# Bias rows on all partitions, the condition's expert part as columns, last biases opened early, epsilon as a statistics triple

## The edit

`ROWS1`, `ones_f`, `key_terms` and `BEO` become 128 partitions tall; all but the first partition are cleared by GpSimd, and the products of a bias row run over 128 partitions. The load of the rows moves from SyncE's queue to ScalarE's, behind the clearing. The statistics get a third triple, of no data but with a sum of squares of 128 times epsilon, so the aggregate gives the variance with epsilon and the separate addition goes. The condition's part of the hidden blocks becomes seven one-column products, put between the fillers of the top-16 search; VectorE adds them to the hidden biases. The biases of the gate and of the experts are opened in the last norm, in other columns of their banks, and the gate's product moves behind the first expert.

```diff
-        ROWS1 = sb("ROWS1", [1, NROW * P + NE])
+        ROWS1 = sb("ROWS1", [P, NROW * P + NE])
-        ones_f = sb("ones_f", [1, P])
+        ones_f = sb("ones_f", [P, P])
-        key_terms = sb("key_terms", [1, CH, NC])
+        key_terms = sb("key_terms", [P, CH, NC])
-        BEO = sb("BEO", [1, NE, P])
-        stats = sb("stats", [P, 6])
-        var_eps = sb("var_eps", [P, 1])
+        BEO = sb("BEO", [P, NE, P])
+        stats = sb("stats", [P, 2, 9])
+        HB = sb("HB", [P, NHB])
...
+        def expert_out(e):
+            return bank(e, P, 2 * P)
+        gate2_out = bank(NE, P, 2 * P)
+        hidden_cond = bank(BRSUM, 2 * P, 2 * P + NHB)
...
-            sp.dma_start(ROWS1[:, :], rows).then_inc(loaded["rows"], 16)
...
             pool.memset(zero_b[:, :], 0.0).then_inc(zeros_ready, 1)
+            pool.memset(ROWS1[:, :], 0.0).then_inc(rows_cleared, 1)
...
-                pool.wait_ge(var_ready.sem, var_ready.count(p))
-                pool.tensor_tensor(rstd[:, :], var_eps[:, :], minus_half[:, :], ALU.pow).then_inc(rstd_done.sem, 1)
+                pool.wait_ge(aggr_done.sem, aggr_done.count(p))
+                pool.tensor_tensor(rstd[:, :], mean_var[:, 1:2], minus_half[:, :], ALU.pow).then_inc(rstd_done.sem, 1)
...
                     norm(p)
+                if p == 0:
+                    pool.memset(key_terms[:, :, :], 0.0)
+                    pool.memset(BEO[:, :, :], 0.0).then_inc(more_cleared, 1)
...
+            act.wait_ge(rows_cleared, 1)
+            act.dma_start(ROWS1[0:1, :], rows).then_inc(loaded["rows"], 16)
             act.wait_ge(loaded["first"], 16)
...
+                    if j == 0:
+                        act.wait_ge(hidden_cond_read, 1)
                     act.activation(HE[:, j, :], hidden_block(j), ACT.Silu,
-                                   bias=vcol(3, "hidden", j)).then_inc(hidden_ready, 1)
+                                   bias=HB[:, j:j + 1]).then_inc(hidden_ready, 1)
...
                 if p == PROTO_AT:
-                    for j in range(NHB - 1):
-                        if j == HID:
-                            pe.wait_ge(x_saved.sem, x_saved.count(p))
-                            pe.wait_ge(e2o_read, 1)
-                        hidden_part(j, 2, True, False)
+                    pe.matmul(gate2_out, ones_f[:, :], row(ROW[3, "gate2"]), start=True, stop=True)
+                    for e in range(NE):
+                        pe.matmul(expert_out(e), ones_f[:, :], BEO[:, e, :], start=True, stop=True)
                     pe.wait_ge(vw_last_read, 1)
-                    pe.matmul(bank(BQ, 0, 512), zero_b[:, :].broadcast_to([P, P]),
-                              zero_b[:, :].broadcast_to([P, 512]), start=True, stop=False)
-                    pe.matmul(router_logits, ones_f[:, :], router_bias, start=False, stop=False)
-                    hidden_part(NHB - 1, 2, False, False)
+                    pe.matmul(router_logits, ones_f[:, :], router_bias, start=True, stop=True)
+                    logits_part(2)
+            def hidden_cond_products(j0, j1):
+                for j in range(j0, j1):
+                    ins = pe.matmul(bank(BRSUM, 2 * P + j, 2 * P + j + 1), w(3, "hidden", (3 * j + 2) * P), cond,
+                                    start=True, stop=True)
+                if j1 == NHB:
+                    ins.then_inc(hidden_cond_done, 1)
...
                 pe.matmul(bank(BX, 0, NC), HT[:, :], QK3[:, :], start=True, stop=True).then_inc(ps_done, 1)
-                for j in range(NHB):
-                    hidden_part(j, 0, False, False)
-                pe.wait_ge(exp3_done, 1)
+                for j in range(NHB - 1):
+                    if j == HID:
+                        pe.wait_ge(e2o_read, 1)
+                    hidden_part(j, 0, j >= HID, False)
                 pe.wait_ge(pw_ready, 1)
                 pe.transpose(bank(BX, P, 2 * P, NC), PW[:, :], ident).then_inc(pwT_done, 1)
-                logits_part(0, False)
-                logits_part(2, False)
+                hidden_part(NHB - 1, 0, False, False)
+                logits_part(0)
                 pe.wait_ge(pwT_ready, 1)
...
-                pe.matmul(bank(BX, 0, P), ones_f[:, :], row(ROW[3, "gate2"]), start=True, stop=False)
-                pe.wait_ge(hidden_ready, 1)
-                pe.matmul(bank(BX, 0, P), HE[:, 0, :], w(3, "gate2"), start=False, stop=True).then_inc(gate2_done, 1)
                 for e in range(NE):
-                    pe.matmul(bank(e, 0, P), ones_f[:, :], BEO[0:1, e, :], start=True, stop=False)
                     for r in range(2):
                         pe.wait_ge(hidden_ready, 2 + 2 * e + r)
-                        ins = pe.matmul(bank(e, 0, P), HE[:, 1 + 2 * e + r, :], E2O[:, 2 * e + r, :], start=False,
-                                        stop=(r == 1))
+                        ins = pe.matmul(expert_out(e), HE[:, 1 + 2 * e + r, :], E2O[:, 2 * e + r, :], start=False,
+                                        stop=(r == 1), skip_group_check=True)
                     ins.then_inc(expert_done, 1)
+                    if e == 0:
+                        pe.wait_ge(hidden_ready, NE + 1)
+                        pe.matmul(gate2_out, HE[:, 0, :], w(3, "gate2"), start=False, stop=True,
+                                  skip_group_check=True).then_inc(gate2_done, 1)
...
                                 pe.wait_ge(steps[i].sem, steps[i].count(p, 2 * half))
                                 idle(IDLE["search"], BSET)
+                                if half in (2, 3) and 4 * (half - 2) + i < NHB:
+                                    hidden_cond_products(4 * (half - 2) + i, 4 * (half - 2) + i + 1)
...
+            dve.memset(stats[:, :, 6:8], 0.0)
+            for pair in range(2):
+                dve.memset(stats[:, pair, 8:9], P * EPS[2 * pair])
...
-                dve.bn_aggr(mean_var[:, :], stats[:, :]).then_inc(aggr_done.sem, 1)
-                dve.wait_ge(aggr_done.sem, aggr_done.count(p))
-                dve.tensor_scalar(var_eps[:, :], mean_var[:, 1:2], EPS[LAYER[p]], None,
-                                  ALU.add).then_inc(var_ready.sem, 1)
+                dve.bn_aggr(mean_var[:, :], of_layer).then_inc(aggr_done.sem, 1)
...
+            def read_hidden_cond():
+                dve.wait_ge(hidden_cond_done, 1)
+                dve.tensor_tensor(HB[:, :], hidden_cond, vcol(3, "hidden", 0, NHB), ALU.add).then_inc(hidden_cond_read, 1)
```

More of the change, by code:

```diff
@@ L306, in bank, with row @@
             return PS[0:rows, i, a:b]
-        def row(i, n=1):
-            return ROWS1[:, i * P:(i + n) * P]
+        def row(i, n=1, rows=P):
+            return ROWS1[0:rows, i * P:(i + n) * P]
         router_bias = ROWS1[:, NROW * P:]
@@ L316, in build @@
         zeros_ready = sem("zeros_ready")
+        rows_cleared = sem("rows_cleared")
+        more_cleared = sem("more_cleared")
         consts_ready = sem("consts_ready")
@@ L349, in build @@
         aggr_done = event("aggr_done", NORMED)
-        var_ready = event("var_ready", NORMED)
         rstd_done = event("rstd_done", NORMED)
@@ L411, in build @@
         router_tanh = sem("router_tanh")
+        hidden_cond_done = sem("hidden_cond_done")
+        hidden_cond_read = sem("hidden_cond_read")
         hidden_done = sem("hidden_done")
@@ L525, in fold_biases @@
                 if l == 2:
-                    m2 = row(ROW[2, "m2"])
+                    m2 = row(ROW[2, "m2"], 1, 1)
                     ins = pool.tensor_tensor(m2, m2, GATES[0:1, 2, GATE[2]["m2"], :], ALU.mult)
@@ L529, in fold_biases @@
                     n = NGATES[l]
-                    biases = row(ROW[l, "m2" if l == 0 else "so"], n).rearrange("p (r d) -> p r d", d=P)
+                    biases = row(ROW[l, "m2" if l == 0 else "so"], n, 1).rearrange("p (r d) -> p r d", d=P)
                     ins = pool.tensor_tensor(biases, biases, GATES[0:1, l, 0:n, :], ALU.mult)
@@ L650, in copy_qk @@
                     act.wait_ge(qk_done, qk_products(p))
-                    act.activation(key_terms[:, :, :], bank(n, 0, CH * NC, 1).rearrange("p (h k) -> p h k", h=CH),
+                    act.wait_ge(more_cleared, 1)
+                    act.activation(key_terms[0:1, :, :], bank(n, 0, CH * NC, 1).rearrange("p (h k) -> p h k", h=CH),
                                    ACT.Copy).then_inc(qk_ready, 1)
@@ L742, in experts @@
                 act.wait_ge(gate2_done, 1)
-                act.activation(TH[:, :], bank(BX, 0, P), ACT.Tanh, scale=0.5).then_inc(tanh_ready, 1)
+                act.activation(TH[:, :], gate2_out, ACT.Tanh, scale=0.5).then_inc(tanh_ready, 1)
             preload(ACT.Exp, -1)
@@ L1145, in hidden_part @@
             def hidden_part(j, part, start, stop):
-                wt = VWH[0:NC, j, :] if part == 1 else w(3, "hidden", (3 * j + part) * P)
-                src = (HT[:, :], PWT[0:NC, :], cond.broadcast_to([P, P]))[part]
-                return pe.matmul(hidden_block(j), wt, src, start=start, stop=stop)
```

(41 more changed lines are left out.)

## The program it belongs to

```python
def _layer_norm(x, gamma, beta):
    mu = jnp.mean(x, axis=-1, keepdims=True)
    var = jnp.mean(jnp.square(x - mu), axis=-1, keepdims=True)
    return (x - mu) * jax.lax.rsqrt(var + LN_EPS) * gamma + beta   # 1e-6 in layers 0 and 1, 1e-5 in 2 and 3
...
anchor = jnp.broadcast_to(global_anchor[:, None, :], nx.shape)
combined = jnp.concatenate([nx, evidence, anchor], axis=-1)
router_probs = jax.nn.softmax(combined @ router_W + router_b, axis=-1)
h = jax.nn.silu(jnp.einsum('btc,ecr->bter', combined, e_w1) + e_b1)
expert_out = jnp.einsum('bter,erh->bteh', h, e_w2) + e_b2
routed = jnp.sum(expert_out * router_probs[..., None], axis=-2)
g = jax.nn.sigmoid(jax.nn.silu(combined @ gate_w1 + gate_b1) @ gate_w2 + gate_b2)
return x + g * (routed @ out_w + out_b)
```

## The kernel as it stood

| what | before |
|---|---|
| median of 3 timed runs | 122.57 us (122.33 to 122.58) |
| profiled execution, its time | 122.55 us |
| its span, slowest core | 120.8 us |
| spans of the 8 cores | 120.6, 120.7, 120.6, 117.9, 118.0, 117.8, 120.7, 120.8 us |
| mean granted clock of the 8 cores | 0.964, 0.962, 0.967, 0.982, 0.980, 0.982, 0.965, 0.966 |
| busy: TensorE, weight load, VectorE, ScalarE, GpSimd | 112.2, 70.8, 74.7, 59.9, 31.5 us |
| granted TensorE clock in the last four of 40 slices | 0.9, 0.6, 0.5, 0.5 |
| chain that ended last, share of the span | TensorE 78%, VectorE 11%, ScalarE 6% |

### One profiled run, no edit

How to read it: one execution, slowest core, us unless ns; L and a number is a source line. 1 busy time by engine, 2 the same in 40 slices (tenths; PEclk the granted TensorE clock), 3 DMA queues, 4 the chain that set the end, 5 groups by cost and what they waited for, 6 DMA issues and landing times.

```text
span 120.8 us, 2262 instructions; the slowest of 8 cores (117.8 to 120.8 us)
## 1 busy us (share of the span) xinstructions
PE 112.2 (93%) x806; PEld 70.8 (59%) x806; DVE 74.7 (62%) x294; ACT 59.9 (50%) x180; POOL 31.5 (26%) x57
## 2 busy tenths in 40 slices
PE   7999999989999999999998999998999999989990
PEld 2364565455674466553444794645576758879770
DVE  6436965766353784589997485569748756243322
ACT  5505950285548682045665535738604845647300
POOL 4100953030101075106873301108530201100000
PEclk9999999999999999999999999999999999999655
DMA  4796999983000000000000000000000000000000
GB/s 104 156 283 195 305 327 340 348 302 144 5 0 0 0 0 0 5 0 0 3 0 3 5 0 0 0 0 0 5 0 0 0 0 3 5 3 0 0 0 22
DMA packets 2174, 7.74 MB, mean 64 GB/s; under 512 B 753, under 2 KB 1521, under 8 KB 1777
## 3 DMA queue, kind: packets, MB, share of 16 engines
q1 hardware_dynamic: 2018, 7.53, 19.9%
q10 hardware_dynamic: 144, 0.07, 0.2%
HBM read 7.53 MB, written 0.07 MB: 63 GB/s over the span
## 4 chain that ended last, share of the span: by engine, by line
PE 78%; DVE 11%; ACT 6%; issue 2%; POOL 1%; DVEq 0%; POOLq 0%
PE PS L794 15%; PE PS L1055 5%; PE PS L1149 4%; PE PS L1089 4%; PE PS L994 4%; PE PS L812 3%; ACT E L683 3%; PE PS L1183 3%; PE PS L1039 3%; PE PS L1141 3%; PE PS L1133 3%; PE PS L984 2%; PE PS L1124 2%; PE PS L1064 2%; DVE MX L1452 2%; PE PS L1112 2%
## 5 line engine op out<-in xcount | busy, mean ns | idle before, releaser
L794 PE MATMUL PS<-zero_b 128*128 128x512 bf16 x99 | 30.5, 416 | 0.9 <-POOL zero_b L508 0.9
L794 PEld LDWEIGHTS PS<-zero_b 128*128 128x128 bf16 x99 | 10.5, 115 | 10.3 <-issue 5.2
L518 POOL TENSOR_TENSOR rstd<-var_eps,minus_half 128x1 f32<-128x1 f32 x10 | 5.5, 551 | 34.0 <-DVE var_eps L1303 34.0
L683 ACT ACTIVATE E<-PS,MX 128x128 f32<-128x128 f32 (+1 forms) x36 | 9.4, 367 | 4.3 <-DVE MX L1446 3.1
L628 ACT ACT_TABLE_LOAD x8 | 10.3, 1283 | 0.1
L1452 DVE TENSOR_REDUCE MX<-PS 128x4 f32<-128x308 f32 (+2 forms) x18 | 8.7, 531 | 1.8 <-PE PS L994 0.7
L633 ACT ACTIVATE X<-PS 128x128 f32<-128x128 f32 x9 | 2.5, 278 | 11.2 <-DVE stats L1299 11.2
L576 POOL TENSOR_TENSOR HS<-E 128x256 f32<-128x256 f32 (+1 forms) x6 | 3.8, 635 | 16.2 <-ACT E L683 16.2
L683 ACT ACTIVATE EC<-PS,MX 128x77 f32<-128x77 f32 x24 | 5.4, 357 | 4.9 <-DVE MX L1452 4.9
L1310 DVE TENSOR_SCALAR XN<-X,mean_var,rstd 128x128 f32<-128x128 f32 x10 | 3.5, 347 | 6.9 <-POOL rstd L518 6.9
L1503 DVE COPY PT<-PS 128x512 f32<-128x512 f32 (+2 forms) x10 | 6.3, 630 | 1.7 <-PE PS L1055 1.7
(11 more groups left out here) (249 smaller groups left out, 248.6 us busy)
## 6 DMA issues: line engine op xcount, KB each, us to landing
W<-in_w SPq DMA_DIRECT2D x1, 2052.5 KB, 22.1
W<-in_w SPq DMA_DIRECT2D x1, 1920.0 KB, 12.7
W<-in_w SPq DMA_DIRECT2D x1, 1600.0 KB, 18.0
W<-in_w SPq DMA_DIRECT2D x1, 832.0 KB, 6.7
W<-in_w SPq DMA_DIRECT2D x1, 256.0 KB, 4.8
W<-in_w SPq DMA_DIRECT2D x1, 192.0 KB, 4.4
W<-in_w SPq DMA_DIRECT2D x1, 128.0 KB, 2.3
TABLES<-in_tables SPq DMA_DIRECT2D x1, 128.0 KB, 12.6
```

Of the source, the lines that this page charges most:

```text
L518: pool.tensor_tensor(rstd[:, :], var_eps[:, :], minus_half[:, :], ALU.pow).then_inc(rstd_done.sem, 1)
L683: ins = act.activation(dst[:, j, :], scores_at(p, c, j, j + 1), ACT.Exp, bias=MX[:, c, j:j + 1])
L794: pe.matmul(bank(at, 0, 512), zero_b[:, :].broadcast_to([P, P]), zero_b[:, :].broadcast_to([P, 512]), start=True, stop=True)
```

## Timing with the edit

Faster: a run takes 5.2% less time than it did.

The kernel after takes **116.18 us** (115.77 to 116.26) against 122.56 us, a ratio of 0.9477 (95% interval 0.9452 to 0.9501): 6.4 us less, more than forecast and just below the range.

The account below looks back on a forecast made before the run. Bound by TensorE's queue, partly fillers, VectorE and ScalarE close behind, then a serial TensorE tail at about half clock in the last slices. Sum: -4.0 - 0.7 - 0.6 + 0.4 + 0.5 = -4.4, so 118.2 us, range 116.4 to 120.0.

Parts of the forecast that it names:

- The tail: Last block's end: biases opened in the last norm leave expert products waiting only for ScalarE's activations; estimated 4.0 us less.
- The bias pairs: Ahead of the tail: seven one-partition pairs (0.41 us against 0.22) and key terms give 1.5 us, perhaps 0.7 on the path.
- The epsilon step and the last norm: Ten norms: dropped epsilon step counted at 0.2 us less; last norm, where setup work shrinks, 0.4 us less.
- The search: Top-16 search: seven one-column products, about 0.14 us each, less cheaper rows before, may delay first transposes by 0.4 us.
- The clock: Thinner last norm may let the clock fall before the hidden products: 1.5 us more, weighed at a third, 0.5.

## Afterwards

### Why the prediction was right on the direction and wrong on the main cause and the size

The main cause of the measured outcome is the zero-padding of the bias rows, from one partition to 128. With the tall rows alone, in the old order, the kernel took 116.99 us of the 122.5 before; with the whole change but the rows read from one partition again it took 120.12 us against 116.18. With the same tall tiles but products over 32 partitions nothing of the gain was left (122.46 us beside 122.48); over 96 it was there (117.07 us).

In the table the path runs from the first weight product to the first hidden activation of the experts, and the tail from there to the end of the last addition. The parts are taken with the padding first; the first three are all from it:

| part | us | from |
|---|---|---|
| dearer products and neighbours ahead of the tail | 1.63 | path 103.68 to 102.05, means of eight cores, tall rows alone |
| the same in the tail | 1.54 | tail at full clock, 6.00 to 4.46 |
| TensorE's clock in the tail | 2.2 | slowest core's tail, 8.22 against 6.00 at full clock |
| epsilon triple | 0.50 | path 103.68 to 103.18, alone |
| early opening of the last biases | 0.59 | tail 4.46 to 3.87 |
| early bias pairs and condition columns, on the path | -0.2 | what is left: 103.68 - 101.75 - 1.63 - 0.50 |

They sum to 6.3 us, against 6.38 measured. In the tail the padding and the early opening overlap, so their shares hang on the order in which they are taken. With the new order on one partition, the four cores whose clock stayed also had a tail of 3.87 us: taken first, the early opening is worth 6.00 - 3.87 = 2.13 us at full clock, and the padding adds nothing there but the clock.

- **The tail, forecast at 4.0 us less: nearly the right size, by a part of the means.** It became 4.35 us shorter on the slowest core. The step put all of it to opening the biases early, out of the way of the expert products. On one partition that did not hold the clock: it fell on four of eight cores, and their tails were 5.48 to 6.01 us. Padding alone, in the old order, took the slowest tail from 8.22 to 4.46 us; the early opening on top of it was worth 0.59. The closing operations also came nearer to the last activation (1.86 us to the end, estimated 2.15).
- **The bias pairs, forecast at 0.7 us ahead of the tail: the step that failed most.** The 0.41 against 0.22 us for a pair was read right, but only the pair itself was priced, and only half of that was put on the path. Padding took 1.63 us off the path. Between full products the next group pays too. In the tail the gate took 0.42 for 0.22 us and two expert pairs 0.64 for 0.45 us, so one bias row costs 0.38 us there. Ahead of the feed-forward of layer 1 the first pair behind took 0.42 for 0.33 us, so a row costs 0.28 us.
- **The epsilon step and the last norm, forecast at 0.2 and 0.4 us.** The triple alone shortened the path by 0.50 us. TensorE's 0.4 us of waiting for the normalised tile was taken as a bound and is none: with the triple alone that wait fell by 0.2 us, and the rest came off where TensorE shows no such wait; how is not shown. In the last norm the column products save 0.93 us, but the bias pairs opened early now stand in the same place. From the normalised tile to the first hidden activation it is 4.65 us, against 4.74 us with the tall rows alone.
- **The search, forecast to lose 0.4 us: right in size.** From the statistics behind window attention to those behind the search it is 19.79 us, where it was 19.47 us, 0.32 us more. The column products alone cost 0.46 us, less than the 0.14 us for each of the seven; the forecast named no row for that price.
- **The clock, charged at 0.5 us for a fall that might come earlier: wrong way.** On the kernel after it was 1.000 on all eight cores. The forecast took the thinner last norm for the danger. With the new order on one partition the clock did fall that early, on four cores; with tall rows and the same thin last norm it stayed. The kernel before also spoke against empty time as the cause: its slowest core's TensorE shows busy without a gap from 110.0 to 112.5 us, and the clock fell within the next half microsecond. The last 0.8 us of that stretch were a one-partition bias pair and the gate's pair behind it. Products over 32 partitions allowed the fall too (0.965 on one core), while over 96 partitions, and over 128 with the tall rows alone, no core's clock was below 0.997 in the profiled execution. Two things stay open: why some cores of one execution keep their clock with short rows (seven of eight with 32 partitions), and whether it is the short products or the time lost around them that the clock answers to.

The sum came 1.9 to 2.0 us short (4.4 forecast, 6.4 measured): 0.9 in the pairs ahead of the tail, 0.5 for the clock's risk, 0.35 in the tail, the rest in the norms and the start.

A page of the Trainium skill bears on the pairs: "TensorEngine Tiling (Array Packing)", in Tiling Modes, says that changing the tiling mode, not just the tile, drains TensorE, and lists row modes of 32, 64 and 128 rows. The runs fit it: 32 partitions cost what one did (0.41 us a pair), 96 cost what 128 did (0.22 us), and at each change the weight load no longer ran ahead. That the span of a product sets its mode is a reading which no run here shows by itself; 64 was not tried.

### What to carry to other kernels

A product over one partition between full products is not a cheap one: here a bias row cost 0.28 us more ahead of a feed-forward and 0.38 us more in the tail than the same row over 128 zero-padded partitions, a third to a half of it on the group behind it. Padding paid for its clearing, which lay at the start and on GpSimd, and 96 partitions did as well as 128, but 32 no better than one. When the granted clock falls at the end of a chain of short products, look at their shapes before moving work away, and price a dear instruction together with its successor. Two parts of a change that free the same stretch, as padding and early opening did in the tail, need a run without each before their shares are stated.

### What the runs showed of the hardware that was not expected

- The cost of a short product is one of changing span: 0.19 us on the pair that enters, and 0.09 to 0.20 us on the products behind it. Three one-partition pairs in a row took 0.67 us, 0.22 us each, as over 128 partitions. Where the next products are column blocks of the array (the value products of self-attention, 24 in 0.79 us before and after), only the first was saved: 0.41 to 0.22 us.
- A busy TensorE can lose its clock. In the stretch from 110.0 to 112.5 us of the kernel before, the slowest core's TensorE shows 2.50 of 2.50 us busy, its weight load 2.14; with tall rows alone, from 110 to 112 us, both show 2.00 of 2.00. The Trainium skill, in "Trainium Kernel Development and Optimization", Performance Expectations, calls matmul busy time a bad measure of how close a kernel is to its roofline and the weight load's share a good one; these two stretches agree, since only the latter tells them apart. It does not tell whether the clock falls: with the rows on 32 partitions, a core whose clock stayed (0.999) showed the same 2.50 and 2.14 us in the same place (109.0 to 111.5 us).
- The fall differs from core to core of one execution: with the epsilon triple alone the cores' clocks lay between 0.965 and 1.000, their tails between 5.99 and 8.32 us, for the same program.
